# Adding a per-edge term to the attention logit: bias on ScalarE, or a second matmul on TensorE

## The diff under test

ScalarE's stage `add_v`, which added the share to the mask, is gone. TensorE now writes the transposed mask by an ordinary f32 matmul against the identity, and adds to it, in PSUM, a second matmul whose weights are the share's column, broadcast along the free axis. TensorE waits for the share directly. A semaphore `s_copied` orders ScalarE's copy of the node's share ahead of its use.

```diff
-                        act.activation(s_low[:, q:q + 1], acc_b[:, bass.ds(at + S_DST, 1)], ACT.Copy, scale=ALPHA)
-
-                    def add_v(turn, q):
-
-                        act.wait_ge(v_made, turn * RING + (q + 1))
-                        for u in range(GROUP):
-                            last = act.activation(spread_e[:, q, u, :], spread_e[:, q, u, :], ACT.Identity,
-                                                  bias=v_edge[:, q, u:u + 1])
-                        last.then_inc(spread_made, 1)
+                        act.activation(s_low[:, q:q + 1], acc_b[:, bass.ds(at + S_DST, 1)], ACT.Copy, scale=ALPHA).then_inc(s_copied, 1)

                     def add_dst(turn, q):
                         act.wait_ge(v_turned, turn * RING + (q + 1))
+                        act.wait_ge(s_copied, turn * RING + (q + 1))
                         act.activation(raw[:, q % 2, :], ps_v[:, q % 2, :], ACT.Identity,
                                        bias=s_low[:, q:q + 1], scale=ALPHA).then_inc(raw_made, 1)
...
-                    staggered(act, [(add_v, 4), (to_prob, 5), (add_dst, 4), (stage, 0), (copy_probT, 5)])
+                    staggered(act, [(to_prob, 5), (add_dst, 4), (stage, 0), (copy_probT, 5)])
...
                     def turn_v(turn, q):

-                        pe.wait_ge(spread_made, turn * RING + (q + 1))
+                        pe.wait_ge(v_made, turn * RING + (q + 1))
...
                         for u in range(GROUP):
-                            last = nc.tensor.transpose(ps_v[:, q % 2, u * P:(u + 1) * P], spread_e[:, q, u, :], ident[:, :])
+                            nc.tensor.matmul(ps_v[:, q % 2, u * P:(u + 1) * P], spread_e[:, q, u, :], ident[:, :],
+                                             start=True, stop=False)
+                            last = nc.tensor.matmul(ps_v[:, q % 2, u * P:(u + 1) * P], v_edge[:, q, u:u + 1].to_broadcast([P, P]),
+                                                    ident[:, :], start=False, stop=True)
                         last.then_inc(v_turned, 1)
```

More of the change, by code:

```diff
@@ L1775, in gnn @@
                 v_made = sem("v_made")
-                spread_made = sem("spread_made")
+                s_copied = sem("s_copied")
                 v_turned = sem("v_turned")
```

## The program it belongs to

```python
z = h @ W.T
logits = z[src] @ a_src + z[dst] @ a_dst + e_feat @ a_e
e = leaky_relu(logits, 0.2)
m = segment_max(e, dst);  ex = exp(e - m[dst]);  denom = segment_sum(ex, dst)
h_out = segment_sum((ex / denom[dst])[:, None] * z[src], dst)
x = layernorm(x + h_out)
```

## Where the time went without the edit

| | before |
|---|---|
| time, median of 3 (lowest to highest) | 7672.73 us (7667.25 to 7673.19) |
| the profiled execution: time / span | 7655.27 us / 7653.5 us |
| TensorE matmul (PE) busy | 5373.7 us (70%) |
| TensorE weight load (PEld) busy | 3464.7 us (45%) |
| VectorE (DVE) busy | 4414.1 us (58%) |
| ScalarE (ACT) busy | 2447.1 us (32%) |
| GpSimd (POOL) busy | 5089.6 us (67%) |
| attention gathers, first to last start | 5298.5 to 7582.4 us |

### Its profile

One profiled execution on the slowest core, in us unless ns is written; L12 is line 12 of the kernel. 1 busy time (PEld: TensorE's weight loads), 2 busy tenths in 40 slices (PEclk: granted clock), 3 DMA queues, 4 the chain that ended last, 5 costly groups with the idle time before them and its releaser, 6 DMA issues. The chain is left out here.

```text
span 7653.5 us, 106718 instructions
## 1 busy us (share of the span) xinstructions
PE 5373.7 (70%) x19514; PEld 3464.7 (45%) x19514; DVE 4414.1 (58%) x12206; ACT 2447.1 (32%) x7784; POOL 5089.6 (67%) x5387
## 2 busy tenths in 40 slices
PE   7999777777777777665656566776666666666664
PEld 3443444444444444443434344444555555555553
DVE  8871777777433333554555544336666666666667
ACT  2333111111111111000000000005666666666666
POOL 0000777777777776777777777774777777777774
PEclk9999999999999998777777777668999999999998
DMA  4445444444444445555555553332333333333333
GB/s 158 153 168 189 138 147 147 146 147 146 149 149 157 152 152 162 152 147 150 145 149 148 148 138 113 111 111 83 106 105 106 106 106 106 106 106 105 106 106 101
DMA packets 431691, 1017.25 MB, mean 133 GB/s; under 512 B 161112, under 2 KB 227032, under 8 KB 406405
## 3 DMA queue, kind: packets, MB, share of 16 engines
q0 software_dynamic: 255552, 698.40, 32.7%
q1 hardware_dynamic: 119266, 187.63, 7.3%
q10 hardware_dynamic: 56800, 130.45, 4.8%
HBM read 791.00 MB, written 225.08 MB: 133 GB/s over the span
## 5 line engine op out<-in xcount | busy, mean ns | idle before, releaser
L1025 POOL DMA_INDIRECT gathered_f<-table_f,index x1716 | 1640.1, 956 | 705.6 <-issue 485.3
L1820 POOL DMA_INDIRECT gathered_z<-z_table,index x1824 | 1729.6, 948 | 563.8 <-issue 459.4
L1422 POOL DMA_INDIRECT gathered_b<-table_b,index x1716 | 1629.5, 950 | 551.5 <-issue 475.0
L1565 PE MATMUL ps_sum_b<-gathered_b,match_b 128*128 128x257 f32 x3432 | 1310.1, 530 | 804.8 <-DMA gathered_b<-table_b,index 568.3
L1565 PEld LDWEIGHTS ps_sum_b<-gathered_b,match_b 128*128 128x128 f32 x3432 | 819.2, 258 | 1282.3 <-issue 653.8
L1208 PE MATMUL ps_sum_f<-gathered_f,match_f 128*128 128x257 f32 x3432 | 975.9, 414 | 564.7 <-DMA gathered_f<-table_f,index 510.5
L1959 PE MATMUL ps_o<-gathered_z,probT 128*128 128x258 f32 x3648 | 1026.8, 430 | 389.3 <-ACT probT L1861 389.3
L1208 PEld LDWEIGHTS ps_sum_f<-gathered_f,match_f 128*128 128x128 f32 x3432 | 639.5, 199 | 952.0 <-DMA gathered_f<-table_f,index 521.2
L1475 DVE TENSOR_TENSOR acc_b<-acc_b,ps_sum_b 128x257 f32 x858 | 362.9, 423 | 1123.3 <-PE ps_sum_b L1565 1100.5
L1959 PEld LDWEIGHTS ps_o<-gathered_z,probT 128*128 128x128 f32 x3648 | 723.9, 208 | 591.8 <-issue 334.9
L1086 DVE TENSOR_TENSOR acc_f<-acc_f,ps_sum_f 128x257 f32 x858 | 362.7, 423 | 975.7 <-PE ps_sum_f L1208 955.5
(11 more groups left out here) (270 smaller groups left out, 5948.1 us busy)
## 6 DMA issues: line engine op xcount, KB each, us to landing
table_f<-acc_b ACTq DMA_DIRECT2D x98, 1024.0 KB, 4.2
table_b<-acc_b SPq DMA_DIRECT2D x98, 1024.0 KB, 4.6
feat_b<-in_edge_attr_dram SPq DMA_DIRECT2D x66, 781.2 KB
gathered_z<-z_table,index POOLq DMA_INDIRECT x1824
gathered_f<-table_f,index POOLq DMA_INDIRECT x1716
gathered_b<-table_b,index POOLq DMA_INDIRECT x1716
slots_sb_a<-sorted_f SPq DMA_DIRECT2D x456, 8.0 KB
z_table<-z_row SPq DMA_DIRECT2D x49, 129.0 KB, 2.1
```

Of the source, the lines that this page charges most:

```text
L1025: pool.indirect_dma_start(gathered[:, q, u, 0:D], None, rows_of_f, bass.IndirectOffsetOnAxis(ap=index[:, q, u:u + 1], axis=0)).then_inc(la ...
L1422: pool.indirect_dma_start(gathered[:, q, u, 0:D], None, rows_of_b, bass.IndirectOffsetOnAxis(ap=index[:, q, u:u + 1], axis=0)).then_inc(la ...
L1565: last = nc.tensor.matmul(ps_sum[:, q % SUM_BANKS, 0:COUNT + 1], match[:, q, u, :], gathered[:, q, u, 0:COUNT + 1], start=(u == 0), stop=( ...
L1820: pool.indirect_dma_start(gathered[:, q, u, 0:DENOM + 1], None, z_table.ap(), bass.IndirectOffsetOnAxis(ap=index[:, q, u:u + 1], axis=0)). ...
```

## On the chip

Slower: a run takes 3.2% more time than it did.

| | before | after |
|---|---|---|
| time, median of 4 | 7671.89 us (7667.25 to 7673.19) | 7919.9 us (7918.25 to 7921.17) |
| ratio after / before | | 1.0324, 95% interval 1.0306 to 1.0342 |
| the profiled execution: time / span | 7655.27 / 7653.5 us | 7918.25 / 7916.0 us |
| attention gathers, first to last start | 5298.5 to 7582.4 us | 5309.2 to 7841.5 us |
| step of a group, from these starts | 5.011 us | 5.556 us |

The step is the distance from the first to the last gather, divided by 455.75 (1824 gathers have 1823 distances, four to a group). The stretch between the two grew from 2283.9 to 2532.3 us, by 248.4 us; the medians differ by 248.0 us. (The two profiled executions differ by 263.0 us. 10.7 us of that lie ahead of the first gather, where both kernels are the same, and 3.4 us behind the last.) The time went into the attention stage, spread evenly over its groups.

What follows compares the result with a forecast made beforehand. GpSimd bounds the kernel before at 5.0 us a group; with turn_v at 2.05 us TensorE takes over at 5.5 us. The extra 0.5 us on 456 groups makes 228 us, so 7900 us, range 7780 to 8110.

Steps and rivals of the forecast that it cites:

- GpSimd sets the pace of before: Attention stage: GpSimd's gathers and gaps take 5.0 us a group; ScalarE and TensorE have slack, so dropping four activations gains nothing.
- 12 more passes: TensorE's turn_v: eight f32 matmuls replace four transposes, 16 passes instead of 4, adding 1.3 to 1.6 us to 0.60.
- The figure of 0.11: Distance between passes in us, read within the old 0.60 us turn_v, with the last pass counted at 0.28.
- The 0.13: Time per pass in us, from a series of 16 128-column passes that took 2.1 us.
- The rival: TensorE's turn_v: f32 weight loads don't overlap with the stream; step near 6.8 us, time near 8500 us; no separate chance given.
- The 0.21 us: Time per pass without overlap, from a 2-column series, 1.7 us for 8, at a lower clock.
- After turn_v the step needs about 3.48 us more: Attention step after turn_v: 0.1 to raw, 0.85 to the copy, copy 0.58, 0.15 to the sums, sums 1.80 us.
- The mis-sized term: ScalarE's copy of the probabilities was put 0.85 us after the start of raw.
- The start of raw: ScalarE's raw was put 0.1 us after the end of turn_v.
- The sum: Attention stage: the step grows by 0.5 us on 456 groups, 228 us in all, to 7900 us.
- the start of the sums: TensorE's sums were put 0.15 us after ScalarE's copy of the probabilities.
- The way to no change: Weight loads hide fully and the copy comes earlier; step under 5.0 us, GpSimd rules, 7673 us; 10% for within 0.2%.

## Looking back

### Why the prediction held

The main cause: to transpose the mask and add the edge's share (turn_v), the change gives TensorE 16 passes for a group instead of 4, a pass being one MATMUL instruction of the profile. That part of its step takes 1.96 us instead of 0.60, and the step in program order, with its way through ScalarE and back, becomes 5.56 us where the gathers on GpSimd allow 5.01. Two runs show it from both sides. With the second matmul left out (8 passes) the kernel took the time of before, ratio 1.0001 (0.9991 to 1.0011). With the old transposes made four times (16 passes) and ScalarE's adding left as it was, it took 1.0307 times before (1.0289 to 1.0324), against 1.0324 for the change. The rest of the step counts as well: with all 16 passes, but ScalarE's copy of the probabilities put ahead of the three small activations of a later group (its index and two copies of the node's share), the ratio was 1.0061 (1.0044 to 1.0077).

Point by point:

- *GpSimd sets the pace of before, so ScalarE's lost work buys nothing.* Right. In the run without the second matmul ScalarE lacks the four activations as well, TensorE keeps up, the time doesn't move, and the step is 5.005 us, as in the kernel before (5.011).
- *12 more passes at 0.11 to 0.13 us make turn_v 2.0 to 2.2 us.* Slightly too long; it took 1.96. By the prediction's own numbers, 0.60 plus 1.3 to 1.6, the lower end is 1.9. The passes are 0.112 us apart: (1.96 - 0.275) / 15, the last one counted at its mean of 275 ns. The figure of 0.11 read inside the old turn_v was the good one. The 0.13 came from busy time divided by a count, in a series of 16, which includes the last pass's run-out; without it the distance there is 0.12. That series was not of f32 matmuls either: its 16 passes are transposes of columns that lie four elements apart, with weight loads of 209 ns where the old turn_v had 141 (medians). The Trainium skill, "TensorE: Matmul & The Clock Gate", section "Back-to-back issue gap", has about 81 ns for a pair of weight load and matmul at 128 columns. By that page 15 pairs and a run-out of 0.275 would be an estimated 1.49 us; this trace has 0.112 us for an f32 pass, and the measurement decides.
- *The rival: weight loads of f32 might not overlap with the stream, at 0.21 us a pass, and the time would be near 8500 us.* They overlap: a weight load lasts 190 ns by itself and passes still follow each other every 0.112 us. The 0.21 us was read where the granted clock was 0.58. Broadcast weights load like the others (192 and 190 ns in the middle).
- *After turn_v the step needs about 3.48 us more.* It needed 3.60 on average (5.556 less 1.96). The mis-sized term is ScalarE's: the copy of the probabilities starts 1.04 to 1.12 us after raw, ScalarE's first activation on turn_v's result, not 0.85. Two small terms were too long. The start of raw after turn_v was put at 0.1 and took 0.03 to 0.04; no row gave the 0.1, as raw started a full 1.00 us after turn_v in the step that the prediction read. The sums follow the copy by 0.14 us in two steps of three and by 0.05 in the third, 0.11 on average, not 0.15. In the three small activations between raw and the copy, the second starts 0.26 to 0.33 us after the first where it had been 0.10. A register load stands at that place in the program. What goes with the longer gap is that ScalarE has just been held at its wait for TensorE. The kernel before shows it too: between 5600 and 7520 us raw was held by turn_v in 74 groups, and in every one of them the copy came over 0.95 us after raw; of the 308 other groups that was so in 15. That the register load is covered when ScalarE runs ahead, and not when it is late, fits these rows, but no run took the load away.
- *The sum: 228 us more, 7900 us.* Measured were 248.0 us and 7919.9 us. The step was forecast at 5.5 us less GpSimd's 5.0, and came to 5.556 less 5.011. The terms themselves add up to 5.53. That this lies within 0.03 us of 5.556 is in part luck: the terms that were too long make 0.20 us (turn_v 0.09, the start of raw 0.07, the start of the sums 0.04), and those too short 0.23 us, nearly all of it the 0.21 us of the copy.
- *The way to no change, that the copy comes earlier than the chain has it.* The run with the copy put ahead of the three small activations shows how near that was: the copy started 0.59 us after raw, the step was 5.099 us, and the time over before fell from 3.2% to 0.6% and did not vanish.

One thing the prediction took for granted and did not say: the granted clock of TensorE. It built the step from rows at the upper level. In the kernel before, the sums of a group took 2.25 us on average between 5600 and 7500 us (854.1 us for 379 groups), not 1.98, because some ran at a lower clock:

```profile
L1959 PE MATMUL ps_o<-gathered_z,probT 128*128 128x258 f32 x3032 | 854.1, 431 | 323.4 <-ACT probT L1861 323.4
```

Had that gone on, 0.27 us a group would have been an estimated 120 us more. It did not go on, as the last part shows. The prediction gave no reason for it, so here it was lucky.

### What to carry to other kernels

Moving work from an engine that waits to another that waits is not free: add up the receiver's step in program order, with the waits for results that come back to it from other engines, and compare that with the present bound. An f32 matmul that replaces a transpose is two passes for one, and a second accumulating matmul doubles that again, however little arithmetic it stands for. When such a loop has become the bound, look first at what the other engine does between the two links: here three small activations, with a register load among them, put behind the copy gave back 0.46 us of a 5.56 us step.

### What the runs showed of the hardware

The granted clock rose with the longer turn_v. In the kernel before, TensorE's timeline has slow sums, in about one group of five, 20 to 45 us apart:

```profile
6448.94 1.98 PE L1959 MATMUL ps_o<-gathered_z,probT 128*128 128x258 f32 x8 [0.78 <-ACT probT L1861]
...
6453.88 3.63 PE L1959 MATMUL ps_o<-gathered_z,probT 128*128 128x258 f32 x8 [0.78 <-ACT probT L1861]
...
6473.96 3.46 PE L1959 MATMUL ps_o<-gathered_z,probT 128*128 128x258 f32 x8 [0.78 <-ACT probT L1861]
```

The same eight passes take 1.98 us, and 3.63 or 3.46 us in such a step; what the engine did just ahead of them, a wait, turn_prob and 0.78 us of waiting, is the same. The mean granted clock of the stage was 0.93 to 0.94, a mixture of the levels of 1.2 and 2.4 GHz. In the kernel after it was 1.00 throughout, the level of 2.4 GHz. The same stretch of the kernel before, then of the kernel after:

```profile
6500.00:7000.00 500.00, 336.07 (x1602) 258.05 (x1601) 337.13 (x1100) 337.04 (x1102) 378.18 (x400) 0.94 0.39 106
...
6500.00:7000.00 500.00, 378.44 (x2520) 339.12 (x2519) 297.84 (x990) 213.61 (x630) 340.78 (x361) 1.00 0.36 95
```

(The columns: bounds, length, busy time and instructions of PE, PEld, DVE, ACT and POOL, granted clock, DMA share, GB/s.) It was 1.00 as well in this stretch of all four other kernels, the one with 8 passes in turn_v and the one with transposes alone there included. The mean duration of a pass of the sums fell from 431 to 392 ns. In the kernel before the slow sums cost nothing that shows, since TensorE had slack (1.15 us of waiting in the step read) and GpSimd set the pace: without them, with 8 passes, the step is 5.005 us against 5.011.
